# Order of two VectorE steps, and a product that nobody reads, in the weighted spreadings of a graph network

**Profile.** One profiled execution on the slowest core, in us unless ns is written; L12 is line 12 of the kernel. 1 busy time (PEld: TensorE's weight loads), 2 busy tenths in 40 slices (PEclk: granted clock), 3 DMA queues, 4 the chain that ended last, 5 costly groups with the idle time before them and its releaser, 6 DMA issues. The chain is left out here.

```text
span 18632.9 us, 582040 instructions
## 1 busy us (share of the span) xinstructions
PE 11953.8 (64%) x194032; PEld 9405.6 (50%) x194033; DVE 12119.1 (65%) x25807; ACT 7522.9 (40%) x21291; POOL 7854.7 (42%) x7665
## 2 busy tenths in 40 slices
PE   5666666666630166686776677777775676676668
PEld 4455555555520055564545555655564464455456
DVE  8555555555542266679996766776676676667666
ACT  0111111111112145574445544654573374465356
POOL 0666666666666434303331055125405603622630
PEclk8667676666755589898888866876695597688679
DMA  7333333333346468688998677777687888878877
GB/s 297 104 102 103 101 103 103 102 101 103 103 128 157 89 246 282 226 300 300 336 318 250 236 264 255 257 266 264 223 291 275 291 282 284 308 264 282 305 261 247
DMA packets 1719990, 4103.19 MB, mean 220 GB/s; under 512 B 337506, under 2 KB 626240, under 8 KB 1719094
## 3 DMA queue, kind: packets, MB, share of 16 engines
q1 hardware_dynamic: 1288470, 3065.78, 51.5%
q0 software_dynamic: 431248, 1034.11, 14.7%
q10 hardware_dynamic: 144, 1.60, 0.0%
HBM read 2932.16 MB, written 1702.21 MB: 249 GB/s over the span
## 5 line engine op out<-in xcount | busy, mean ns | idle before, releaser
L1443 POOL DMA_INDIRECT messages<-exp_stage,exp_block_rows x3324 | 3463.7, 1042 | 5953.5 <-DVE exp_stage L1361 2823.1
L845 POOL DMA_INDIRECT records<-rec,row_i x3125 | 3201.2, 1024 | 2191.8 <-DVE rec L746 1333.9
L1584 PEld LDWEIGHTS sum_sums<-sum_slots,sum_onehot 128*128 128x128 bf16 x93072 | 2523.6, 96 | 1136.1 <-issue 1134.2
L1584 PE MATMUL sum_sums<-sum_slots,sum_onehot 128*128 128x48 bf16 (+1 forms) x93072 | 2679.7, 183 | 626.1 <-DVE h L1510 485.0
L1307 PE MATMUL exp_rows<-tab,h 128*128 x13296 | 1743.1, 305 | 1194.2 <-issue 463.8
L1301 PE MATMUL exp_rows<-tab,h 128*128 x39888 | 2074.3, 211 | 558.2 <-ACT exp_stage L1399 251.3
L1301 PEld LDWEIGHTS exp_rows<-tab,h 128*128 128x128 bf16 x39888 | 1814.5, 110 | 1004.2 <-issue 880.1
L1541 ACT ACTIVATE sum_onehot<-iota_b,sum_late_places 128x128 bf16<-128x128 bf16 x5817 | 1910.1, 391 | 767.7 <-PE sum_sums L1584 684.2
L1307 PEld LDWEIGHTS exp_rows<-tab,h 128*128 128x128 bf16 x13296 | 1281.7, 130 | 1655.3 <-issue 1617.5
L1423 ACT CAST exp_stage<-exp_rows 128x576 bf16<-128x576 f32 x1662 | 1047.0, 640 | 1691.9 <-PE exp_rows L1307 1438.1
L1361 DVE TENSOR_TENSOR exp_stage<-exp_times,exp_stage 128x384 bf16<-128x384 f32 x1662 | 926.4, 558 | 1094.3 <-ACT exp_stage L1407 939.2
(11 more groups left out here) (299 smaller groups left out, 22588.8 us busy)
## 6 DMA issues: line engine op xcount, KB each, us to landing
sum_slots<-messages SPq DMA_DIRECT2D x1662, 576.0 KB, 5.3
exp_places<-src_places SPq DMA_DIRECT2D x1662, 512.0 KB
sum_slots<-messages SPq DMA_DIRECT2D x277, 600.0 KB, 5.4
messages<-zeros SPq DMA_DIRECT2D x124, 1149.0 KB
l_places<-dst_places SPq DMA_DIRECT2D x277, 512.0 KB
recc<-records SPq DMA_DIRECT2D x277, 448.0 KB
l_gate<-records SPq DMA_DIRECT2D x277, 448.0 KB
records<-fill SPq DMA_DIRECT2D x215, 576.0 KB, 12.8
```

Source lines behind the costliest of these rows:

```text
L845: pool.indirect_dma_start(rec_dram, bass.IndirectOffsetOnAxis(ap=row_i[:, g, k:k + 1], axis=0), rec[:, g, k, :], None).then_inc(put[g], 16)
L1443: pool.indirect_dma_start(lines, bass.IndirectOffsetOnAxis(ap=row_d[:, c, g:g + 1], axis=0), stage[:, c, g, :], None, element_offset=0 if ...
L1584: last = pe.matmul(sums[:, c % RS, g, 0:width], onehot[:, c % RS, g * B + k, :], of[:, n * width:(n + 1) * width], start=n == 0, stop=n == ...
```

**Timings so far.**

- median of three runs: 18629.69 us (18624.16 to 18641.91)
- the profiled execution: time, span: 18634.74 us, 18632.9 us
- busy: PE, DVE, ACT, POOL: 64%, 65%, 40%, 42% of the span
- granted TensorE clock, mean: 0.745
- weighing `exp_times` L1351, first and last start: 6586.3 and 13402.1 us, x1662
- `sum_unread` L1572, 128x512, in `collect`: 0.60 us or 0.38 us
- `exp_times` L1277, 128x384: 0.50 us narrow (11200.75), 0.33 us wide (7000.52)

**Task.**

```python
# layer 0:  xw = h @ w;   agg[dst] += edge_weight * xw[src]
# layer 2, twice:         x = segment_sum(x[src] * edge_weight[:, None], dst)
# layer 3, three times:   prop(h) = segment_sum(w[:, None] * h[row], col)   # w factored into node scales
```

**Modification.** In a weighted slot VectorE now does the weighing of the unit two back first, and the third part of the unit five back after it. Ahead of each weighted unit's 24 products TensorE does one more product of 512 columns into the same buffer; the first real products overwrite it, and nothing reads it. It stands behind the wait for the buffer.

```diff
                                             lone_wait(pe, x_out[u % 2], i * (UT // 2) + (bo + u // 2 + 1 - NW // 2))
+                                    if weighted:
+
+                                        pe.matmul(got[:, u % NW, 0, :], ident_b[:, :], flat[:, 0:512],
+                                                  start=True, stop=True)
                                     for a in range(per):
...
-                        steps = ((UC + 3, third_term), (UC, weigh))
+                        steps = ((UC, weigh), (UC + 3, third_term))
```

**Predicted.** With the ring of waits open, DMA transfers were to bound the weighted stages: 290 us saved narrow, 125 us wide, a few tens more if DMA passes 0.89, about 440 us in all, giving 18190 us, range 18050 to 18400.

**After the run.** Run time stayed within half a per cent, up by 0.16%.

The changed kernel takes 18662.92 us (median; 18631.8 to 18724.68) against 18634.84 us of the kernel before: a ratio of 1.0016, 95% interval 1.0009 to 1.0024. It is slower by 28 us, where 440 us less were forecast.

What follows compares the result with a forecast made beforehand.

Steps and rivals of the forecast that it cites:

- the ring of waits: Narrow stage: weighing, ScalarE's first and second parts, VectorE's third part, next weighing wait in turn, 3.92 us per chunk.
- the clock rises: Narrow stage: closer products and the added one raise TensorE's clock from 0.61, where it was 75% busy.
- the transfers become the limit: Weighted stages: DMA sets the pace at share 0.89, 3.4 us per narrow chunk and 4.0 us per wide one.
- TensorE falls under the transfers: Narrow stage: with a higher clock TensorE, busy 2.94 us per chunk, needs less time than the DMA transfers.
- the term for the transfers: Savings at the DMA limit: 290 us in two narrow stages, 125 us in the wide one.
- this direction, with a low clock as its cause: Slower side: clock stays low, TensorE needs 4.14 us per narrow chunk; 18780 us; chance of slower by over 0.2% 0.07.

**Why the forecast of 440 us less was wrong.**

The change: VectorE weighs the new unit before it rounds an old third part, and TensorE does an unread product of 512 columns ahead of each unit. The forecast: 18190 us, since the ring of waits opens, the clock rises, and the transfers become the limit.

**The ring was read rightly.** With the old order, cutting TensorE's 24 products a unit to 8 left the narrow stages at 1080.7 and 1080.9 us, against 1084.8. They hung on ScalarE's second part, VectorE's third part and the weighing behind it. With the new order VectorE no longer waits for ScalarE's second part (206.6 us of 900 before, none after).

**The clock rose, and it was worth little.** The granted clock of the first narrow stage went from 0.61 to 0.85. With the product alone, in the old order, it rose to 0.90 and the kernel took 18651.55 us, ratio 1.0000. TensorE: Matmul & The Clock Gate in the Trainium skill, in its part on the clock gate, has the clock follow activity; by that rule, the trace agrees. But a clock is worth nothing on an engine that does not set the pace, and little on one that stands still between its instructions.

**The step that failed: "TensorE falls under the transfers".** The forecast took TensorE's busy time, 2.94 us of 3.92 per narrow chunk, as all the time that it needs, and put the time in which it stands without a reason at nothing. This is the main cause of the outcome: once the ring is open, TensorE's 24 separate products a unit set the pace of the narrow stages. In the changed kernel TensorE was busy 2.95 us per narrow chunk and stood 0.98 us more without a wait that the profile shows, together 3.93 of 4.03 us; of 900 us, 161.6 went by inside a unit's products, where the program has no wait. VectorE waited 154 us of 900 for TensorE's rows and 121 us more for something that the view doesn't name. Shown by the run that kept the new order, the added product and all columns and made 8 products of the 24 (it leaves out the addition of the second and third part): idle time inside the products 0.0, narrow stages 972.3 and 991.4 us against 1114.2 and 1134.1, wide 976.8 against 1187.8, the kernel 18229.88 us. The same edit in the old order gave 4 us in a narrow stage. That run prices the 24 products as a whole: it cut TensorE's busy time to 2.47 us per chunk as well as its stops to 0.56. The kernel before hid the limit, since the two lie side by side: the ring gave 1085 us, the new order without the added product, at nearly the same clock, 1095 to 1100 us; and in its narrow window TensorE stood only 5.7 us inside the row products without a wait. The stops show up where the order lets TensorE run ahead.

**The wide stage missed for another reason.** Its products hardly stop (20.7 us of 1000). There a new ring shows: TensorE waits, by the view, 215.2 us for ScalarE's copy out of one of two buffers, VectorE 281.6 us for TensorE's rows (1.5 before), and at a turn's start TensorE's load of 12 window numbers took 2216 ns (median), 902 in the kernel before. The forecast had neither. This is read from the waits; no run had a third buffer or an earlier load. That TensorE's products are a part of the ring is shown: with 8 of 24 the stage fell by 211 us.

**That 18229.88 us lies near the forecast of 18190 is in part luck.** With 8 products the narrow stages took 3.51 and 3.58 us per chunk, where 3.4 were forecast for the transfers, and the wide one 3.53, where 4.0 were: 206 us saved and not 290, 259 and not 125. The DMA share was 0.82 and 0.94, not 0.89 in both. So the term for the transfers is not borne out stage by stage.

**Why slower, and not only no faster.** The new order alone is faster, 18596.64 us, ratio 0.9973: the wide stage gained 78 us, and the narrow ones lost 15 and 11. The unread product, which cost nothing in the old order (ratio 1.0000), cost 30, 14 and 39 us in the three stages of the new one, 83 us in sum, since it now stands on the engine that sets the pace or is part of the ring. So some 50 us gained and 80 lost. The higher clock seems to have paid for much of the product: TensorE's busy time per narrow chunk was 2.86 us without it at a clock of 0.67 and 2.95 us with it at 0.85. The forecast had named this direction, with a low clock as its cause; the clock was high, and it happened all the same.

**Transfers were not the limit of the narrow stages.** Without the data of the scatters the DMA share fell from 0.75 to 0.40, and the narrow stages stayed at 1116.9 and 1130.2 us. The wide one fell from 1187.8 to 1143.4 us, so there traffic had a small part; TensorE's loads took 850 ns in that run, not 2216.

**What stays open.** Why TensorE stops inside its products. The stops come in the same units of nearly every turn, in handfuls of one to five products each 0.74 us. Cutting products and weight loads to a third at equal columns takes them out of the products, cutting traffic doesn't. Late instructions would look like this. Runtime: NRT & Kernel Launch in the Trainium skill, under Instruction fetch mechanics, has each engine fetch its program in blocks of 256 instructions, mostly hidden, with a stall where a taken branch leaves what is loaded. The traces here speak against such a stall in the loop: they record instruction transfers (80 packets, 1.31 MB, in the queue that grows and shrinks with TensorE's program), but none of them from 10650 to 11700 us, while the stops come in every turn. Moving the loop by 96 instructions moved the stops by a few products only, which speaks against blocks at fixed places of the program. A run that was to raise the count of instructions without products left no more instructions in the record, so instructions are not told apart from products, weight loads and the register steps between them. Of the pause between turns most is known: TensorE's load of the window numbers took 1254 ns in the narrow turn read.

**What to carry to other kernels.**

Before a wait is opened, price the next limit by what each engine needs from start to start, not by its busy time. The trace of before may not show that need: here TensorE's stops were nearly absent (5.7 us of 900) until the order let it run ahead, so a busy share of 75% was no proof of room, and a run with the order alone was the way to find out. Price each stage by itself, with its own buffers: a sum that comes out near the measured time can hide two errors. Work that keeps a clock high is free only on an engine with room, so the decision on it has to be taken again whenever the order changes; and many small products that can be one wide product are the first thing to change on such an engine, if the sum that they made can be had elsewhere.

**What the runs showed of the hardware.**

- TensorE can stop for about 0.5 us at a time inside a row of products without any wait, with one to five products between the stops; this took 161.6 of 900 us in the changed kernel's narrow window and 0.0 with a third of the products for the same columns. No packet of an instruction queue came in that window.
- One load of 12 values to TensorE's registers (L868) took between 845 and 3082 ns in the changed kernel; in the wide stage 902 ns (median) before, 2216 in the changed kernel, 850 in the changed kernel without the scatters' data.
- The last stage of the kernel ran at 1.2 GHz in some profiled executions (PEclk 0.50 or 0.51) and mostly at 2.4 GHz in others (0.84), 152 us in five of the nine traces and 96 us in four, in programs that don't differ there. That fits the two groups of times 55 us apart, more than the whole effect of the change.
